# Six transformer layers on eight cores: zero matmuls ahead of the values of each pass, layer norm by centring products, the middle slot turned in a second bank, a new order of stages

### Which function is being tuned?

```python
# attention: 16 heads of 64, windows of 32 tokens, each looks at its own and the one before
q, k, v = split(shift_tokens(x) @ Wqkv)          # 128 -> 3 * 1024
q, k = l2norm(q) * q_scale, l2norm(k) * k_scale  # then rotary tables with a scale per token
x = softmax(8 * q @ k.T + mask) @ v @ Wo + x
# feed-forward net
t = shift_tokens(x); mu = t.mean(-1); var = ((t - mu) ** 2).mean(-1)
xn = (t - mu) / sqrt(var + 1e-5) * ln_g + ln_b
a, gate = split(xn @ W1 + b1)                    # 128 -> 2 * 341
x = (a * gelu(gate)) @ W2 + b2 + x
```

### What was edited?

Four zero matmuls of 512 columns stand ahead of the values of each pass, before the wait for the turned probabilities. The layer norm no longer transposes x1 and takes statistics on VectorE: a product with (identity minus 1/128) centres it, ScalarE squares, a product with 1/128 gives the variance on all rows, and the result feeds gate and up without a transpose back. Odd parts of `turn_qk` use the shared bank 5 (TURN) instead of the pass's own bank, so that two slots can be in turn at once. The rotation tables are built only for the slots of the layer. STARTS and WHEN, and with them the order on every engine, are new.

```diff
+ZEROS_AHEAD = 4
-STARTS = {(0, 0): 1.039, (0, 1): 6.933, (0, 2): 30.833, (1, 1): 50.329, (1, 2): 73.416, (2, 1): 95.685,
-          (2, 2): 119.502, (3, 1): 141.392, (3, 2): 165.459, (4, 1): 187.44, (4, 2): 211.527, (5, 1): 233.578,
-          (5, 2): 257.55}
+STARTS = {(0, 0): 0, (0, 1): 2.51, (0, 2): 6.42, (1, 1): 32.516, (1, 2): 62.695, (2, 1): 81.653, (2, 2): 101.087,
+          (3, 1): 118.56, (3, 2): 136.073, (4, 1): 153.587, (4, 2): 171.1, (5, 1): 188.613, (5, 2): 203.717}
 WHEN = {
...
+        def turn_bank(at, part):
+            return TURN if part % 2 else ATT[SET[at]][0]
...
             def turn_qk(at, part):
...
-                if part:
-                    wait(pe, qkT_out, at, part - 1)
-                elif BEFORE[at]:
+                if part >= 2:
+                    wait(pe, qkT_out, at, part - 2)
+                if part == 0 and BEFORE[at]:
                     wait(pe, hid_done, BEFORE[at])
+                if part % 2:
+                    wait_users(TURN, ORDER["turn_qk"][PLACE["turn_qk"][at, part]])
...
             def values(at, _):
...
-                wait(pe, pT_done, at)
+                wait_users(DOWN, ORDER["values"][PLACE["values"][at, 0]])
+                wait_users(TURN, ORDER["values"][PLACE["values"][at, 0]])
                 wait(pe, v_copied, at)
                 if (layer, g - 1) in FILLED:
                     wait(pe, v_copied, (layer, g - 1))
...
+                for _ in range(ZEROS_AHEAD):
+                    nc.tensor.matmul(ps[:, TURN, :], still[:, 0:P], still[:], start=True, stop=True)
+                wait(pe, pT_done, at)
...
-                nc.tensor.transpose(ps[0:n, ATT[SET[at]][0], T_X1:T_X1 + P], xs1[:, lo:lo + n], ident).then_inc(x1T_mm.sem, 1)
+                nc.tensor.matmul(ps[:, ATT[SET[at]][0], T_X1:T_X1 + n], less_mean[:], xs1[:, lo:lo + n], start=True, stop=True)\
+                    .then_inc(x1c_mm.sem, 1)
+            def variance(at, _):
+                n = tokens(at)[1]
+                wait(pe, squared_x1, at)
+                nc.tensor.matmul(ps[:, ATT[SET[at]][0], T_VAR:T_VAR + n], mean[:], centred2[:, SET[at], 0:n], start=True, stop=True)\
+                    .then_inc(var_mm.sem, 1)
...
-                nc.tensor.transpose(ps[:, ATT[SET[at]][0], T_NORMED:T_NORMED + n], normed[0:n, SET[at], :], ident[0:n, 0:n])\
-                    .then_inc(nT_mm.sem, 1)
...
+                nc.scalar.activation(log_var[:, s, 0:n], ps[:, ATT[s][0], T_VAR:T_VAR + n], ACT.Ln, bias=eps[:]).then_inc(log_var_done.sem, 1)
+                nc.scalar.activation(rstd[:, s, 0:n], log_var[:, s, 0:n], ACT.Exp, scale=-0.5).then_inc(rstd_done.sem, 1)
...
-                nc.vector.bn_stats(stat[0:n, s, :], ps[0:n, ATT[s][0], T_X1:T_X1 + P]).then_inc(stat_done.sem, 1)
-                nc.vector.bn_aggr(mean_var[0:n, s, :], stat[0:n, s, :]).then_inc(aggr_done.sem, 1)
...
+                nc.vector.tensor_tensor(normed[:, s, 0:n], ps[:, bank, T_X1:T_X1 + n], rstd[:, s, 0:n], ALU.mult)\
+                    .then_inc(normed_done.sem, 1)
```

More of the change, by code:

```diff
@@ L72 @@
 MOST = max(len(slots) for slots in FILLED.values())
-KIND = {at: {(1, MIDDLE): 3, (2, MIDDLE): 4}.get(at, at[1]) for at in FILLED}
 SEQUENCE = sorted(FILLED)
+KIND = {at: n if n < 7 else max(6, n - 3) for n, at in enumerate(SEQUENCE)}
 SET = {}
@@ L117 @@
 WHEN = {
[L118 to L130, removed]
@@ L144 @@
[L144 to L150, removed]
@@ L166 @@
[L166 to L169, removed]
+    "fill": [[0, 0.9, 11.88], [0, 0.9, 2.97, 10.27, 11.17], [0, 8.71, 9.61, 15.812, 18.09],
[3 rows of a table added]
+    "take_values": [[12.9], [11.665, 12.254], [21.71, 25.506], [16.544, 24.414, 30.073], [8.47, 18.487],
+                    [10.226, 18.174], [6.525, 12.155], [6.535, 12.165], [13.984, 14.573], [6.469, 7.058]],
@@ new lines @@
+    "take": [[1.02, 1.92], [1.17, 1.92, 3.99], [1.74, 9.849, 10.63], [1.02, 4.04, 11.087, 11.987, 14.045],
+             [1.02, 2.3, 4.635], [1.02, 1.92, 3.967, 6.466], [1.02, 1.92, 4.026], [1.02, 1.92, 4.036],
+             [1.02, 1.92, 5.965], [1.02, 2.3, 4.74]],
+    "square": [[2.48, 3.08], [2.48, 3.08, 5.05], [2.42, 11.75, 13.092], [6.28, 9.837, 12.547, 13.147, 14.725],
+               [1.7, 2.98, 5.315], [2.48, 3.08, 4.647, 7.146], [2.48, 3.08, 4.706], [2.48, 3.08, 4.716],
+               [2.48, 3.08, 6.645], [1.7, 4.14, 5.42]],
@@ new lines @@
+    "sines": [[1.7, 2.6], [2.16, 3.1, 8.18], [3.33, 11.062, 11.752], [2.15, 4.72, 12.215, 13.864, 17.684],
+              [2.805, 5.41, 7.85], [2.137, 3.786, 6.546, 7.236], [2.196, 3.845, 6.975], [2.206, 3.855, 6.985],
+              [3.285, 4.665, 6.645], [1.7, 3.11, 5.55]],
+    "cosines": [[2.354, 3.614], [4.884, 6.144, 9.924], [11.008, 12.268, 13.528], [1.7, 4.72, 11.767, 13.027, 14.725],
+                [1.7, 2.98, 5.5], [1.7, 4.34, 5.6, 8.12], [1.7, 4.34, 5.6], [1.7, 4.34, 5.6], [1.7, 2.96, 6.74],
+                [1.7, 2.98, 6.76]],
@@ new lines @@
+    "rotate": [[4.874, 6.134], [7.404, 8.664, 11.304], [19.04, 20.3, 21.56], [3.08, 6.1, 15.985, 17.245, 18.505],
+               [4.24, 6.76, 8.66], [3.08, 6.86, 9.38, 10.64], [3.08, 6.86, 8.12], [3.08, 6.86, 8.12],
+               [4.22, 5.48, 8.12], [4.24, 5.5, 8.14]],
+    "square_sums": [[3.29, 3.98], [3.79, 4.48, 6.55], [22.2, 22.89, 23.58], [8.597, 14.554, 15.244, 15.934, 16.624],
+                    [4.72, 6.1, 6.79], [4.476, 5.166, 5.856, 7.926], [4.535, 5.225, 5.915], [4.545, 5.235, 5.925],
+                    [3.975, 5.355, 7.365], [2.42, 4.86, 6.24]],
@@ new lines @@
+    "unit": [[7.68, 8.37], [8.92, 11.175, 12.797], [25.626, 26.866, 27.556],
+             [18.424, 19.114, 19.804, 20.494, 21.184], [8.59, 9.28, 10.82], [9.726, 10.416, 11.106, 12.096],
+             [7.734, 8.425, 9.665], [7.745, 8.434, 9.675], [10.724, 11.414, 12.104], [8.349, 9.039, 9.729]],
+    "turn_qk": [[8.49, 9.18], [11.62, 12.12, 14.42], [26.996, 27.696, 28.366],
+                [19.394, 19.924, 20.694, 21.304, 21.994], [9.819, 10.319, 11.63], [10.596, 11.226, 11.996, 12.906],
+                [8.544, 9.235, 10.475], [8.555, 9.245, 10.485], [12.804, 13.304, 14.204], [9.159, 9.849, 10.539]],
@@ new lines @@
+    "copy_qkT": [[9.44, 10], [12.639, 13.199, 15.1], [27.676, 28.486, 29.046],
+                 [20.014, 20.574, 21.314, 21.924, 22.614], [10.439, 10.999, 12.25], [11.316, 11.876, 12.836, 13.526],
+                 [9.165, 10.354, 11.095], [9.175, 10.364, 11.104], [13.424, 14.958, 15.518], [9.779, 10.469, 11.159]],
+    "clamp": [[5.36], [7.93], [24.39], [17.434], [7.6], [8.736], [6.725], [6.735], [8.605], [7.05]],
+    "inverse_norms": [[7.06], [8.3], [25.006], [17.804], [7.97], [9.106], [7.114], [7.125], [9.304], [7.443]],
@@ new lines @@
+    "scores": [[10.68], [16.282], [30.016], [23.794], [12.93], [14.846], [11.774], [11.784], [16.904], [11.839]],
+    "shift": [[12.12, 12.902], [17.992, 19.041], [31.726, 32.775], [25.894, 28.084], [14.64, 16.83],
+              [16.556, 17.605], [13.485, 15.675], [13.495, 15.684], [18.904, 22.404], [13.755, 14.804]],
+    "exponents": [[13.49, 13.832], [19.161, 20.21], [35.036, 35.485], [28.743, 29.519], [17.59, 18.039],
+                  [17.725, 18.774], [16.434, 16.883], [16.445, 16.893], [21.124, 23.573], [14.924, 16.334]],
@@ new lines @@
+    "sums": [[14.375], [20.94], [36.054], [30.194], [18.839], [19.342], [17.452], [17.462], [25.523], [16.903]],
+    "weigh": [[15.997], [23.04], [37.373], [31.779], [20.157], [20.661], [18.771], [18.781], [26.841], [18.221]],
+    "turn_probs": [[16.79], [24.099], [39.001], [33.673], [21.786], [22.29], [20.399], [19.839], [27.9], [19.71]],
+    "values": [[17.602], [25.177], [40.08], [35.018], [22.865], [23.369], [21.478], [20.918], [28.979], [20.789]],
+    "copy_attT": [[18.912], [26.837], [41.74], [37.028], [24.525], [25.029], [23.138], [22.578], [30.639], [22.449]],
@@ new lines @@
+    "out_project": [[20.382], [28.156], [42.659], [38.147], [25.444], [25.948], [24.057], [23.497], [31.558],
+                    [23.368]],
+    "add_x1": [[22.6], [30.226], [47.97], [40.148], [27.945], [28.518], [26.628], [25.568], [34.264], [25.338]],
+    "centre": [[23.57], [31.406], [48.64], [41.118], [28.615], [29.188], [27.298], [26.247], [34.934], [26.008]],
+    "square_x1": [[23.89], [32.146], [49.27], [41.737], [28.935], [29.508], [27.618], [26.567], [35.254], [26.588]],
+    "deviation": [[24.63], [33.516], [50.01], [42.988], [29.774], [31.058], [29.168], [27.317], [35.994], [27.328]],
@@ new lines @@
+    "normalise": [[25.25], [34.136], [50.63], [43.608], [30.755], [31.678], [29.788], [27.937], [36.614], [27.948]],
+    "variance": [[24.26], [32.776], [49.64], [42.308], [29.305], [30.378], [28.488], [26.937], [35.624], [26.958]],
+    "load_gelu": [[26.07], [35.006], [51.499], [44.428], [33.045], [32.498], [30.608], [28.757], [38.352], [28.768]],
+    "feed": [[25.67], [34.606], [51.099], [44.028], [31.394], [32.098], [30.208], [28.357], [37.034], [28.368]],
```

(95 more changed lines are left out.)

66 lines of the change are left out of this document (12 added, 54 removed), and 3 rows, old and new, of the table WHEN.

### What did one profiled run look like?

How to read it: one execution, slowest core, us unless ns; L and a number is a source line. 1 busy time by engine, 2 the same in 40 slices (tenths; PEclk the granted TensorE clock), 3 DMA queues, 4 the chain that set the end, 5 groups by cost and what they waited for, 6 DMA issues and landing times.

```text
span 344.2 us, 10308 instructions; the slowest of 8 cores (339.7 to 344.2 us)
## 1 busy us (share of the span) xinstructions
PE 245.4 (71%) x4416; PEld 158.9 (46%) x4416; DVE 211.2 (61%) x440; ACT 182.5 (53%) x350; POOL 135.4 (39%) x108
## 2 busy tenths in 40 slices
PE   7257957588797784868777786886777867678455
PEld 3234521365562562625545254652645525455344
DVE  2788056745649859498685835749448387663712
ACT  2423625428358566475847537575366385735323
POOL 3430006522737926727270522734307526250000
PEclk9855587958789999999999869898698799978755
DMA  6991000000005220052201422005220002200000
GB/s 168 331 309 60 2 1 0 5 0 2 4 0 186 63 68 4 0 185 64 67 2 22 164 64 65 2 5 182 63 66 4 0 3 63 65 5 0 2 2 11
DMA packets 13948, 19.89 MB, mean 58 GB/s; under 512 B 1680, under 2 KB 10448, under 8 KB 13776
## 3 DMA queue, kind: packets, MB, share of 16 engines
q1 hardware_dynamic: 13904, 19.24, 18.1%
HBM read 19.14 MB, written 0.10 MB: 56 GB/s over the span
## 4 chain that ended last, share of the span: by engine, by line
PE 39%; DVE 25%; ACT 14%; issue 12%; POOL 6%; DMA 2%; SPq 0%; DVEq 0%; POOLq 0%; ACTq 0%
PE ps L671 10%; PE ps L758 8%; PE ps L687 6%; PE ps L744 5%; ACT qkT L943 4%; ACT L968 3%; DVE row_max L1187 3%; DVE raw L1189 3%; DVE xmax L1067 3%; ACT by_cos L956 2%; POOL by_cos L505 2%; DMA mask_u<-mask 2%; DVE raw L1212 2%; DVE raw L1206 2%; DVE row_sum L1198 2%
## 5 line engine op out<-in xcount | busy, mean ns | idle before, releaser
L505 POOL TENSOR_TENSOR by_cos<-raw,rot_cos 128x512 f32<-128x512 f32 x41 | 51.7, 1276 | 153.2 <-ACT raw L904 153.2
L671 PE MATMUL ps<-w_qkv,xs 128*32 128x512 f32 (+1 forms) x656 | 73.1, 567 | 23.1 <-issue 15.6
L514 POOL TENSOR_TENSOR by_sin<-by_sin,by_cos 128x512 f32<-128x512 f32 x41 | 51.5, 1275 | 8.6 <-DVE by_sin L1168 7.6
L943 ACT COPY qkT<-ps 128x512 f32<-128x512 f32 x41 | 23.9, 584 | 54.3 <-PE ps L687 54.1
L671 PEld LDWEIGHTS ps<-w_qkv,xs 128*32 128x32 f32 x656 | 19.3, 120 | 56.9 <-issue 43.4
L758 PE MATMUL ps<-by_cos,w_o 128*128 128x96 f32 (+2 forms) x208 | 36.8, 351 | 11.9 <-ACT by_cos L956 11.9
L758 PEld LDWEIGHTS ps<-by_cos,w_o 128*128 128x128 f32 x208 | 34.5, 259 | 13.8 <-issue 13.8
L687 PE MATMUL ps<-in_a,by_sin 128*128 128x128 f32 x164 | 29.5, 309 | 14.5 <-ACT qkT L943 8.9
L904 ACT COPY raw<-ps 128x512 f32<-128x512 f32 x41 | 23.8, 581 | 22.8 <-PE ps L671 22.7
L744 PE MATMUL ps<-raw,v_row 32*64 32x64 f32 (+1 forms) x1664 | 21.7, 236 | 18.1 <-DVE raw L1212 12.7
L1177 DVE TENSOR_TENSOR by_sin<-by_sin,ps 128x512 f32<-128x512 f32 x41 | 27.8, 682 | 10.9 <-ACT ps L933 7.0
(11 more groups left out here) (121 smaller groups left out, 375.2 us busy)
## 6 DMA issues: line engine op xcount, KB each, us to landing
w_qkv<-Wqkv SPq DMA_DIRECT2D x18, 512.0 KB, 5.7
w_o<-Wo SPq DMA_DIRECT2D x6, 512.0 KB, 4.2
in_c<-pack_c SPq DMA_DIRECT2D x1, 2048.0 KB, 12.8
w<-W SPq DMA_DIRECT2D x6, 341.0 KB, 2.9
w<-W SPq DMA_DIRECT2D x6, 192.0 KB, 3.2
in_w<-pack_w SPq DMA_DIRECT2D x1, 640.0 KB, 6.1
in_a<-pack_a SPq DMA_DIRECT2D x1, 320.0 KB, 3.3
in_b<-pack_b SPq DMA_DIRECT2D x1, 135.0 KB, 7.0
```

Source lines behind the costliest of these rows:

```text
L505: nc.gpsimd.tensor_tensor(by_cos[:, slot].rearrange("p (k h d) -> p k h d", k=2, d=HDIM), raw[:, slot].rearrange("p (k h d) -> p k h d", k ...
L514: nc.gpsimd.tensor_tensor(by_sin[:, slot], by_sin[:, slot], by_cos[:, slot], ALU.add).then_inc(rot_done.sem, 1)
L671: mm = nc.tensor.matmul(ps[WIN * q:WIN * q + WIN, FILL[n % 2], width * i:width * i + width], xs[:, WIN * slot:WIN * slot + WIN], weights[: ...
L943: nc.scalar.copy(qkT[:, slot + 1], ps[:, ATT[SET[at]][0], :].rearrange("p (b i) -> p b i", b=4))\
```

### How long did it take before?

| | before |
|---|---|
| median of 3 runs, us | 346.6 |
| the profiled execution: its own time / span of its slowest core, us | 346.06 / 344.2 |
| mean granted TensorE clock by core (1 is full) | 0.83 to 0.85 |
| TensorE matmuls busy | 245.4 us (71%), 4416 instructions |
| VectorE busy | 211.2 us (61%) |
| ScalarE busy | 182.5 us (53%) |
| GpSimd busy | 135.4 us (39%) |
| chain that ended last: TensorE / VectorE / ScalarE / issue | 39% / 25% / 14% / 12% |

### What was predicted before the run?

No engine is full; the fixed order, with waits between engines, and TensorE's clock bound a layer. Terms 14 + 13 + 4 = 31 us off 346.6 gave 316 us, range 302 to 331 (8 times in 10).

### Faster or slower?

Faster: a run takes 6.3% less time than it did.

The changed kernel takes 324.8 us (median of 4 runs, 324.23 to 325.75); the kernel before, in the same comparison, 345.9 us. The ratio is 0.937 with a 95% interval of 0.930 to 0.945: 21 us off, faster. The profiled execution took 324.9 us; the span of its slowest core is 323.0 us. The mean granted clock of the cores was 0.83 to 0.85 before and is 0.88 to 0.90 now. In some executions of any of these kernels the cores of one die show a lower clock and a longer time; medians are over all runs, and ratios leave such runs out.

What follows compares the result with a forecast made beforehand.

Steps and rivals of the forecast that it cites:

- 14 us from the zeros and the clock: Three slow late layers and the half-clock tail: zeros ahead of the values remove an idle gap, 14 us expected back.
- 13 from the order, the bank and the norm: Five layers behind the first: new order, second bank and shorter norm save 2.5 us a layer, about 13 us.
- 4 from the first layers: First layer and entry to the second, where the order changes most: about 4 us saved.
- a loss of some 20 us: Three late layers slow by up to 6.7 us each, and the tail at half clock: some 20 us there.
- 37 us a layer: Layers behind the first: 37 us each, 2.5 less than the fast layer; the table's 35.0 not expected to be met.
- two small steps off VectorE: Layer norm: the shorter norm takes two small VectorE steps off, counted within the 13 us term.
- the way to a slower kernel: Each pass: late zeros, shared-bank waits and stalls add 1.3 to 2 us, giving 366 us; slower by over 2%: 0.03.
- the estimate was 1.3: Zeros ahead of each pass's values: four products of 512 columns estimated to cost about 1.3 us.

### Why the prediction came out as it did

The forecast was 316 us, from three terms that took 31 us off; measured are 324.8 us, 21 off, inside the range of 302 to 331. The direction was right, and the reasons for it only in part. The forecast expected 14 us from the zeros and the clock, 13 from the order, the bank and the norm, and 4 from the first layers. The first and the last brought nothing that shows, the middle one about 21; that the sum came so near is in part luck, as these errors have opposite signs.

**What bounds the kernel.** The forecast said that no engine is full and that the fixed order with its waits, and TensorE's clock, set a layer's time. The first half is right. In the six passes of layers 2 to 4 TensorE stood without a product for 31.8 us of 127.8 before and 20.0 of 111.1 after.

**The main cause.** The larger part of the gain is the new order of the stages, on condition that q and k turn in two banks: with both, and the old norm, the kernel took 333.2 us, 0.964 of the time before. The new norm brings the rest, on condition of the new order. With the old order put back into the changed kernel it took 350.7 us; with one turn bank put back 351.1 us: both lose, by the medians, all 21 us and some more (ratios to the kernel before 1.019 and 1.014; the second has an interval of 0.996 to 1.031). The first of the two overstates the order, as the new norm fits the old order badly. The second bank alone in the kernel before gave 341.5 us against 346.7, an interval that touches no change.

What the order does can be read from TensorE's waits. It places a fill of values between the values product and the output projection, so that the copy of the attention by ScalarE runs behind it (this wait fell from 11.9 us in 12 waits to 1.2 in 2), fills ahead of the values (12.7 us of waits for the turned probabilities became 0.6, and 1.0 with the zeros left out), and two turns side by side. In the six passes of layers 2 to 4 these waits, and those of the turns for copies, fell from 10.6 to 0.6 us, of 11.8 us by which TensorE's idle time fell. With one bank 26 turns wait for a copy, 18.1 us in all; where the other 9 of the 26 us go was not followed.

The Trainium skill says, in Perfetto Trace Analysis, Identifying Performance Opportunities, that the same gap repeating on an engine can mean too few PSUM buffers for the next tile. The traces agree for the turns: with one bank 0.77 us ahead of the second turn of the pass looked at, and 18.1 us over the span; with two banks 1.0 us over the span. The second bank alone, at 0.988 of the time (0.975 to 1.001), shows that such a gap is worth little until the order can use it.

**The term that failed: 14 us from the zeros and the clock.** The forecast took the late layers' low clock (46.2 us a layer against 39.5) as a loss of some 20 us, three times 6.7, of which the zeros would win back 14. The loss itself was counted too large: from first fill to first fill the trace before has 39.5, 43.9 and 46.2 us, and the last layer's MIDDLE pass takes about 2 us more than that of the fast layer, some 13 us in all without the tail. With the zeros left out the kernel took 326.2 us, 1.4 more by the medians, and the intervals of the two ratios (0.937 to 0.956 and 0.930 to 0.945) overlap. With them added to the kernel before it took 349.1 us against 345.8, an interval of 0.995 to 1.027. They do raise the clock, in the six passes of layers 2 to 4 from 0.92 to 0.97 on the slowest cores and from 0.93 to 0.96 on the mean of eight. In the changed kernel TensorE is busy 91.1 us there with zeros, of which six groups take 6.2, and 90.4 without: the other products cost 5.5 us less at the higher clock, and the zeros take it back. The Trainium skill (TensorE: Matmul & The Clock Gate, Part 1) says that activity releases the clock gate; the runs agree on the clock, and show that on this path it bought nothing that can be told from noise. What the forecast overlooked is that a new order removes the idle gaps itself: without zeros, in the pass looked at, the values product starts right behind a fill.

**The order's term, 13 us, was too small.** The forecast allowed 37 us a layer, and the six passes give just that (111.1 us for three layers). But it compared that with the full-clock layer of before, 39.5, and put the slow layers into the zeros' account. They belong here: over the same three layers the kernel before took 42.6 us a layer. Without any zeros the six passes take 109.8 us, 18.0 less than before, 12.4 of it idle time gone and 5.6 less busy time, at a clock of 0.92 where it was 0.88 (1.6 of the 5.6 is a product just outside the stretch). The last two passes bring 4.8 us more.

**The first layers, 4 us, brought nothing.** The first fill starts at 51.3 us in the trace of the kernel before (not at 63) and at 51.1 after. The first new x comes 8.8 us earlier (91.0 against 99.8), but that of the next pass only 1.4 us (104.9 against 106.3), and at the end of layer 1 both kernels stand at 167.5 and 167.8 us. So the early first pass is mostly a matter of which of two passes goes first. The kernel after has a gap of 3.89 us inside the values product ahead of that first new x, and the output projection behind it took 3.67 us, where it takes 2.00 at full clock; the mean clock over 80 to 100 us was 0.74. By the code the product waits for nothing there. The gap comes on all eight cores after 76 of its 128 instructions (1.7 to 3.9 us), during or just behind a load of weights; its cause was not tried, nor which of the order's places costs time in these layers.

**The norm.** The forecast counted it only as two small steps off VectorE. With the transposing norm put back the kernel took 333.2 us (0.964 of before, interval 0.949 to 0.978), so it is worth 7 to 9 us in the new order. A part of it is the way to gate and up: their wait for the input is 7.2 us in 12 waits with the old norm and 2.3 in 3 with the new. The rest is open; with the old norm the six passes also ran at a lower clock (0.93 against 0.96 on the mean of the eight cores), and why was not tried. In the old order the new norm makes gate and up wait 15.7 us, where the kernel before had 2.3.

**The place of the zeros.** The forecast had them run while VectorE still weighs and transposes, and named as the way to a slower kernel that they come late, at 1.3 to 2 us a pass. They do come late: in the pass looked at, the probabilities were ready at 190.46 us and the zeros ran from 190.67 to 191.64. They cost 1.0 us there (the estimate was 1.3), and over the six passes give about as much back through the clock.

The parts don't add up: taken out of the whole, the order is worth 26 us, the second bank 26, the norm 7 to 9 and the zeros 1, and the whole is worth 21. Put on one after the other they do: the second bank alone brings the ratio to 0.988, the new order (with the zeros) to 0.964, the new norm to 0.937. The order and the bank need each other, and the norm needs the order: bank, norm and zeros in the old order took 350.7 us, where the bank alone there took 341.5. The narrower rotation tables were never tried alone; the two kernels that lost the whole gain had them too.

### What carries over to other kernels?

When engines run fixed orders, read the waits ahead of the busiest engine one by one and ask what ready work could stand there; a buffer that allows such an order and the order itself are one change, and neither can be judged alone. A part that looks harmful in the old order, as the norm here, can be a gain in the new one. A raised granted clock is not time won: look whether the idle time, or the products on the path, shrank by more than the filler costs. Look for the gaps first and fill them with real work, and only what is left with zeros.

### What did the runs show that was not expected?

The mean granted clock and the time went apart in both directions. With the old order in the changed kernel the cores had 0.87 to 0.89 and 350.7 us; without zeros the changed kernel had 0.84 to 0.87 and 326.2 us. The kernel before, at 0.83 to 0.85, took 345.9 us. Between the cores of one kernel the clock does count: in the kernel before the six passes took 130.7 us on the core at 0.86, and 126.3 and 126.0 on the two at 0.91. A clock of 1.00 stood over 168 to 224 us of the kernel after, where TensorE was busy 45.0 of 56 us.
